# Last unit and feed-forward end: y's first parts a step earlier, norms spread over steps, last norm in two halves

## The diff under test

In step LAST, the first half of y for chunk 0 is split into its high and low parts during part 1, and both halves for chunk 2 get their high parts ahead of the token transposes. VectorE's `residual` loses its normalisation (now `attn_scale`), and residual, middle statistics and middle normalisation of sequence 0 are attached to later gating products; those of sequence 1 to later tiles, with the transposes one tile later. The final additions of sequence 0 come after tile 0 of sequence 1. The last norm is computed for two halves of the tokens, its scaling goes to ScalarE (`scale * x + less`), and all four additions are VectorE's. The store waits on one semaphore.

```diff
--- before.py
+++ after.py
@@ -215,7 +215,7 @@
 
         f_lowh, f_lowl, f_up = sem("f_lowh"), sem("f_lowl"), sem("f_up")
         f_silu, f_g, f_hi, f_lo, f_down = sem("f_silu"), sem("f_g"), sem("f_hi"), sem("f_lo"), sem("f_down")
-        f_low2, f_w2, s_finp = sem("f_low2"), sem("f_w2"), sem("s_finp")
+        f_low2, f_w2, s_scaled = sem("f_low2"), sem("f_w2"), sem("s_scaled")
         n_tile = table((b, o) for b in range(BATCH) for o in range(OT))
 
         def xp_order():
@@ -243,7 +243,7 @@
                         order += [("T", 1, kt) for kt in range(KT)]
             return order
 
-        T_MID1 = 7
+        T_MID1 = 8
         XP = xp_order()
         XP_AT = {what: n for n, what in enumerate(XP)}
 
@@ -449,10 +449,7 @@
 
             def store(b):
                 for j in range(NC):
-                    if b and j < 2:
-                        sp.wait_ge(s_finp, j + 1)
-                    else:
-                        sp.wait_ge(s_fin, j + 1 if b == 0 else NC + j - 1)
+                    sp.wait_ge(s_fin, NC * b + j + 1)
                     sp.dma_start(out[b, j * P:(j + 1) * P, :], acc[:, b, j, :]).then_inc(s_out, 16)
             while cursor[0] < len(STREAM):
                 load_slice()
@@ -523,9 +520,7 @@
             def norm_scale(what):
                 n = NORMS[what]
                 pool.wait_ge(s_mv, NC * n)
-                if what == ("fin", 1):
-                    pool.wait_ge(s_nrm, NC)
-                elif n > 1:
+                if n > 1:
                     pool.wait_ge(s_xn, n - 1)
                     if what == ("in", 1):
                         pool.wait_ge(s_xna, 2)
@@ -533,6 +528,17 @@
                 pool.wait_ge(s_lne, n)
                 pool.tensor_tensor(lnr[:, 1, :], lnr[:, 0, :], half_neg[:, 0:NC], ALU.pow).then_inc(s_lnr, 1)
 
+            def last_scale(half):
+
+                n = NORMS["fin", 1] + half
+                at = slice(2 * half, 2 * half + 2)
+                pool.wait_ge(s_mv, NC * NORMS["fin", 1] - 2 + 2 * half)
+                if half == 0:
+                    pool.wait_ge(s_nrm, NC)
+                pool.tensor_scalar(lnr[:, 0, at], mv[:, at, 1], EPS, None, ALU.add).then_inc(s_lne, 1)
+                pool.wait_ge(s_lne, n)
+                pool.tensor_tensor(lnr[:, 1, at], lnr[:, 0, at], half_neg[:, 0:2], ALU.pow).then_inc(s_lnr, 1)
+
             def ahead_of(what):
                 n = RING.index(what) + SW
                 return RING[min(n, RING.index(("w3", 0, 0)))]
@@ -543,12 +549,15 @@
                 if c < 2:
                     for n, s in enumerate(ring):
                         advance(ahead_of(s))
+                        if (t, c, n) == (LAST, 1, 1):
+                            y_low(w, 0, 0)
                         if n == 1 and v is not None:
                             decayed(v, c)
                 else:
                     a, z = O_AT[c]
                     if w is not None:
-                        y_low(w, a, 0)
+                        if (t, c) != (LAST, 2):
+                            y_low(w, a, 0)
                         y_low(w, a, 1)
                     for n, s in enumerate(ring):
                         advance(ahead_of(s))
@@ -579,20 +588,18 @@
             for b in range(BATCH):
                 advance(("A", b, 0))
                 for o in range(OT):
+                    advance(("aux", b, o))
                     if b and o == 1:
                         norm_scale(("fin", 0))
-                    advance(("aux", b, o))
                     if o:
                         advance(("w2", b, o - 1))
-                    if b == 0 and o == 2:
+                    if b == 0 and o == 3:
                         norm_scale(("attn", 1))
-                    if b == 0 and o == 4:
+                    if b == 0 and o == 6:
                         norm_scale(("mid", 1))
                 advance(("w2", b, OT - 1))
-            norm_scale(("fin", 1))
-            for j in range(2):
-                pool.wait_ge(s_nrm, NC + j + 1)
-                pool.tensor_tensor(acc[:, 1, j, :], x_ch[:, 2, j, :], acc[:, 1, j, :], ALU.add).then_inc(s_finp, 1)
+            for half in range(2):
+                last_scale(half)
 
         @block.scalar
         def _(act):
@@ -713,8 +720,9 @@
                 ring = [s for s in step_slices(t, c) if s[0] != "out"]
                 follows = next_chunk(t, c)
                 a, z = O_AT[c] if c >= 2 and w is not None else (None, None)
-                if a is not None:
-                    y_high(w, a, 0)
+                if a is not None and (t, c) != (LAST, 3):
+                    if (t, c) != (LAST, 2):
+                        y_high(w, a, 0)
                     y_high(w, a, 1)
                 waiting = []
                 parts = min(4, len(ring))
@@ -725,6 +733,8 @@
                     else:
                         gate_silu(w, s[2])
                     advance(ahead_of(s))
+                    if (t, c, n) == (LAST, 1, 1):
+                        y_high(w, 0, 0)
                     if n == 0 and v is not None and c == 0:
                         keep_b(v)
                     if a is not None:
@@ -852,6 +862,8 @@
             step(LAST, 0)
             step(LAST, 1)
             step(LAST, 2)
+            y_high(NU - 1, O_AT[3][0], 0)
+            y_high(NU - 1, O_AT[3][0], 1)
             for kt in range(KT):
                 token_high(("mid", 0), kt, xp_bank(("T", 0, kt)))
             step(LAST, 3)
@@ -886,6 +898,9 @@
                     if b == 0 and o == T_MID1:
                         for kt in range(KT):
                             token_high(("mid", 1), kt, xp_bank(("T", 1, kt)))
+            for j in range(NC):
+                act.wait_ge(s_less, 2 + j // 2)
+                act.activation(x_ch[:, 2, j, :], bank[3 + j][:], ACT.Identity, bias=less[:, j:j + 1], scale=lnr[:, 1, j:j + 1]).then_inc(s_scaled, 1)
 
         @block.vector
         def _(dve):
@@ -1167,8 +1182,10 @@
             def attn_norm(b):
                 stats(("attn", b), lambda j: acc[:, b, j, :])
 
+            def attn_scale(b):
+                normalise(("attn", b), lambda j: acc[:, b, j, :], lambda j: acc[:, b, j, :])
+
             def residual(b):
-                normalise(("attn", b), lambda j: acc[:, b, j, :], lambda j: acc[:, b, j, :])
                 dve.wait_ge(s_xres[b], 16 * NC)
                 dve.wait_ge(s_xn, NORMS["attn", b])
                 for j in range(NC):
@@ -1187,12 +1204,14 @@
                     dve.wait_ge(s_acc, n_acc[NU - 2, NC - 1])
                     attn_norm(0)
                 if n == 3:
-                    residual(0)
+                    attn_scale(0)
 
             def tail1(n):
                 if n == 0:
+                    residual(0)
+                if n == 1:
                     mid_norm(0)
-                if n == 2:
+                if n == 3:
                     mid_out(0)
 
             step(LAST, 0, tail0)
@@ -1236,15 +1255,31 @@
                     return bank[3 + j][:]
                 return of
 
-            def final(b):
+            def final_scale(b):
                 stats(("fin", b), final_source(b))
                 dve.wait_ge(s_lnr, NORMS["fin", b])
                 for j in range(NC):
-                    last = dve.tensor_scalar(x_ch[:, 1 + b, j, :], bank[3 + j][:], mv[:, j, 0:1], lnr[:, 1, j:j + 1], ALU.subtract, ALU.mult)
-                    last.then_inc(s_nrm, 1)
-                for j in range(2 * b, NC):
-                    dve.wait_ge(s_nrm, NC * b + j + 1)
-                    dve.tensor_tensor(acc[:, b, j, :], x_ch[:, 1 + b, j, :], acc[:, b, j, :], ALU.add).then_inc(s_fin, 1)
+                    dve.tensor_scalar(x_ch[:, 1 + b, j, :], bank[3 + j][:], mv[:, j, 0:1], lnr[:, 1, j:j + 1], ALU.subtract, ALU.mult).then_inc(s_nrm, 1)
+
+            def final_add(b, j):
+                dve.wait_ge(*((s_nrm, j + 1) if b == 0 else (s_scaled, j + 1)))
+                dve.tensor_tensor(acc[:, b, j, :], x_ch[:, 1 + b, j, :], acc[:, b, j, :], ALU.add).then_inc(s_fin, 1)
+
+            def last_part(half):
+                source = final_source(1)
+                n = NC * (NORMS["fin", 1] - 1)
+                for j in (2 * half, 2 * half + 1):
+                    dve.bn_stats(stat[:, j, :], source(j)).then_inc(s_bn, 1)
+                if half == 0:
+                    dve.wait_ge(s_lnr, NORMS["fin", 0])
+                for j in (2 * half, 2 * half + 1):
+                    dve.wait_ge(s_bn, n + j + 1)
+                    dve.bn_aggr(mv[:, j, :], stat[:, j, :]).then_inc(s_mv, 1)
+
+            def last_less(half):
+                at = slice(2 * half, 2 * half + 2)
+                dve.wait_ge(s_lnr, NORMS["fin", 1] + half)
+                dve.scalar_tensor_tensor(less[:, at], mv[:, at, 0], -1.0, lnr[:, 1, at], op0=ALU.mult, op1=ALU.mult).then_inc(s_less, 1)
 
             low_low(0)
             for b in range(BATCH):
@@ -1252,20 +1287,31 @@
                     if b == 0 and o == 0:
```

(17 more changed lines are left out.)

## The program it belongs to

```python
def _L0_attn_ref(h, in_proj_w, conv_w, conv_b, dt_bias, D, norm_w, out_proj_w):
    proj = h @ in_proj_w.T
    gate, xBC, dt = jnp.split(proj, [INTER, INTER + CONV_DIM], axis=-1)      # INTER 8192
    xBC = silu(depthwise conv of 4 taps over time (xBC) + conv_b)
    x, Bm, Cm = split(xBC)                       # 128 heads x 64, 8 groups x 128 states
    y = _ssd(x, Bm, Cm, D, dt, dt_bias)          # chunked selective scan, chunks of 128
    yg_g = (y * silu(gate)).reshape(Bsz, S, 8, 1024)
    rstd = rsqrt(mean(square(yg_g), -1) + 1e-5)
    return (yg_g * rstd).reshape(Bsz, S, INTER) * norm_w @ out_proj_w.T

def _L0_ffn_ref(x, ...):                         # 512 -> 1376 -> 512, each linear with a rank-16 part
    g = silu(lora_linear(x, w1, A1, B1)) * lora_linear(x, w3, A3, B3)
    return lora_linear(g, w2, A2, B2)            # base + 2 * low-rank

x = hidden_states                                # (2, 512, 512) float32
x = x + layernorm(attn(layernorm(x)))            # "attn" norm after, "in" norm before
x = x + layernorm(ffn(layernorm(x)))             # "fin" norm after, "mid" norm before
```

## The kernel as it stood

| what | us |
|---|---|
| median of 3 runs | 1897.21 (1895.02 to 1898.83) |
| the profiled execution | 1892.6 |
| its span | 1890.8 |
| TensorE busy | 1809.1 (96%) |
| VectorE busy | 1373.0 (73%) |
| ScalarE busy | 1301.4 (69%) |
| GpSimd busy | 787.7 (42%) |
| TensorE busy in 1600 to 1640 us | 33.40 of 40.00, granted clock 0.93 |
| TensorE busy in 1800 to 1840 us | 40.00 of 40.00, granted clock 1.00 |
| TensorE busy in 1875 to 1891 us | 4.93 of 16.00, granted clock 0.77 |

### Its profile

The page is one execution under the profiler, slowest core; times in us unless marked ns, Lnnn a source line. Parts: engine busy times, 40 slices in busy tenths (PEclk is TensorE's granted clock), DMA queues, the critical chain, the costliest instruction groups (busy, mean ns, idle before and its releaser), DMA issues.

```text
span 1890.8 us, 27981 instructions
## 1 busy us (share of the span) xinstructions
PE 1809.1 (96%) x9906; PEld 1467.1 (78%) x9906; DVE 1373.0 (73%) x2141; ACT 1301.4 (69%) x2528; POOL 787.7 (42%) x611
## 2 busy tenths in 40 slices
PE   6878999999999999999999999999999998899997
PEld 5657888888878888787878787888888877677786
DVE  4677877787778778887787788868787878535423
ACT  4877778786868676867787687867777775333342
POOL 2322525343434343434444343444343424355453
PEclk9999999999999999999999999999999999999999
DMA  3335433343334343534352325243533353133342
GB/s 123 139 105 189 126 117 100 123 134 112 95 124 148 106 121 101 170 101 126 101 170 89 122 80 171 81 134 93 172 99 133 93 167 100 41 92 104 110 130 67
DMA packets 134105, 222.68 MB, mean 118 GB/s; under 512 B 11600, under 2 KB 65616, under 8 KB 125520
## 3 DMA queue, kind: packets, MB, share of 16 engines
q1 hardware_dynamic: 133968, 220.91, 37.2%
HBM read 215.62 MB, written 5.24 MB: 117 GB/s over the span
## 4 chain that ended last, share of the span: by engine, by line
PE 78%; ACT 11%; DVE 4%; issue 3%; POOL 2%; DMA 1%; SPq 0%; DVEq 0%; ACTq 0%; POOLq 0%
PE bank L1318 21%; PE bank L1320 20%; PE bank L1319 20%; ACT pm L679 5%; PE bank L1375 5%; PE bank L1385 4%; PE bank L1357 3%; PE bank L1367 3%; ACT sg L709 1%; ACT sw_h L610 1%; POOL yT_l L513 1%; ACT L665 1%; ACT x_ch L660 1%; DMA raw<-w_stream 1%; PE bank L1343 1%
## 5 line engine op out<-in xcount | busy, mean ns | idle before, releaser
L476 POOL TENSOR_TENSOR sw_l<-raw,sw_h 128x512 fp32r<-128x512 f32 x334 | 433.7, 1304 | 802.0 <-ACT sw_h L610 801.8
L1318 PE MATMUL bank<-xT_h,sw_h 128*128 128x512 f32 x1336 | 546.7, 409 | 9.5 <-DVE x_ch L992 3.9
L1320 PE MATMUL bank<-xT_l,sw_h 128*128 128x512 f32 x1336 | 524.2, 392 | 0.0
L1319 PE MATMUL bank<-xT_h,sw_l 128*128 128x512 f32 x1336 | 523.9, 392 | 0.0
L904 DVE SCALAR_TENSOR_TENSOR x_ch<-bank,cpar,x_ch 128x511 f32<-128x511 f32 (+2 forms) x384 | 286.8, 748 | 115.0 <-ACT x_ch L660 105.9
L679 ACT ACTIVATE pm<-pm,gs 128x128 f32<-128x128 f32 x1024 | 320.2, 394 | 0.0
L1318 PEld LDWEIGHTS bank<-xT_h,sw_h 128*128 128x128 f32 x1336 | 253.3, 190 | 72.8 <-issue 16.5
L1319 PEld LDWEIGHTS bank<-xT_h,sw_l 128*128 128x128 f32 x1336 | 253.4, 190 | 56.1 <-issue 6.9
L1320 PEld LDWEIGHTS bank<-xT_l,sw_h 128*128 128x128 f32 x1336 | 253.0, 189 | 55.3
L1318 PE MATMUL bank<-wo_h,yT_h 128*128 128x512 f32 x600 | 241.7, 403 | 16.5 <-POOL yT_l L513 12.7
L660 ACT ACTIVATE x_ch<-bank,cpar 128x512 f32<-128x512 f32 x128 | 99.3, 776 | 198.5 <-PE bank L1320 198.4
(11 more groups left out here) (114 smaller groups left out, 2530.0 us busy)
## 6 DMA issues: line engine op xcount, KB each, us to landing
raw<-w_stream SPq DMA_DIRECT2D x352, 256.0 KB, 4.8
pm<-css SPq DMA_DIRECT2D x64, 1024.0 KB, 4.8
ebc<-ecs SPq DMA_DIRECT2D x96, 256.0 KB, 4.9
raw<-f_stream SPq DMA_DIRECT2D x91, 256.0 KB, 2.8
acc<-x_in SPq DMA_DIRECT2D x8, 256.0 KB, 5.0
gsd<-acc SPq DMA_DIRECT2D x2, 1024.0 KB, 4.9
gs<-gsd SPq DMA_DIRECT2D x16, 128.0 KB, 4.5
x_ch<-x_in SPq DMA_DIRECT2D x8, 256.0 KB, 5.6
```

What stands on the lines that cost most here:

```text
L476: pool.tensor_tensor(sw_l[:, d, :], src, sw_h[:, d, :].bitcast(fp32), ALU.subtract).then_inc(s_lo, 1)
L1318: pe.matmul(to, lh, rh, start=first, stop=False)
L1319: pe.matmul(to, ll, rh, start=False, stop=False)
L1320: return pe.matmul(to, lh, rl, start=False, stop=last)
```

## On the chip

The kernel needs nearly the same time, 0.3% less.

The changed kernel takes 1890.12 us (median of 20 runs, 1885.52 to 1895.09), the kernel before 1895.56 us beside it (median of 20, 1891.52 to 1900.27). The ratio is 0.997 with a 95% interval of 0.9963 to 0.9978: 5.4 us faster, between 4.2 and 7.0.

A forecast was written before the change was run, and what follows sets the result against it. TensorE was taken to decide up to the last feed-forward tile, then a chain of small VectorE and GpSimd steps. Gains of 2.7 + 1.3 + 2.4 + 1.6 = 8.0 us gave 1889.2 us from 1897.21, range 1884.5 to 1894.0.

The forecast's parts named there:

- Feed-forward: Feed-forward of sequence 1: GpSimd no longer stands in the middle norm while the next weights are due; 2.4 us of TensorE wait goes.
- End: From the last lnr: VectorE's 2.96 and 0.96 us become a small product, two ScalarE scalings and one addition; about 1.6 us gained.
- Second yT_l wait: Last unit: TensorE's second wait for yT_l goes, but the sums of squares behind it move up about half; 1.3 us gained.
- Gate and first half of y: Last unit: gate 7 starts without a wait, y's first half is ready early, two TensorE waits become one; 2.7 us gained.
- The way to the other side: Sequence 1's feed-forward: late additions delay store and weights, some 6 us at each of two tiles, ending at 1901; slower 0.03.

## Looking back

### Why the prediction was right, and the step of it that failed

The prediction made 8.0 us out of four parts: 2.7 + 1.3 in the last unit, 2.4 in the feed-forward, 1.6 at the end. The traces gave 5.3, and the runs 5.4 (4.2 to 7.0). The time that it named, 1889.2 us, lies only 0.9 us below the measured 1890.12, and part of that is luck: it was counted down from 1897.21 us, the median of 3 runs, while 20 runs of the same kernel gave 1895.56.

**Main cause of the outcome.** In the profiled execution two edits carry it. GpSimd no longer stands in the middle norm of sequence 1 while TensorE needs weights: the 2.4 us wait goes, and with that edit alone the stretch from the second sum of squares to the last tile became 2.8 us shorter (213.12 for 215.91). And the last norm in two halves, scaled on ScalarE, makes the end 2.4 us shorter: alone 10.25 for 12.68 us. The larger rearrangement, in the last unit, gave 0.53 us in the profiled execution, and 2.1 us with those edits alone in an execution whose clock fell once less. It gave so little since GpSimd's subtractions, moved beside VectorE's work, cost 2.08 us there.

**Feed-forward, forecast 2.4 us: right.** The stretch fell by 2.36 us. Before, GpSimd waited 6.67 us for the statistics of this norm and made the weights' low parts only then, for which TensorE waited 2.37 us:

```profile
1711.78 0.23 POOL L532 TENSOR_SCALAR lnr<-mv 128x4 f32<-128x4 f32 x1 [6.67 <-DVE mv L1083]
```

```profile
1714.92 0.47 PE L1318 MATMUL bank<-xT_h,sw_h 128*128 128x512 f32 x1 [2.37 <-POOL sw_l L476]
```

Now the norm is asked for two tiles after its statistics, and that wait of TensorE is gone.

**End, forecast 1.6 us: right in mechanism, too small.** It was 2.39. From the last lnr, the norm's scale, to the last addition's end 4.56 us became 2.74, so 1.82. Both sides of this were counted short. Of before, the last addition was read from the chain of waits as 0.96 us, but the timeline has two additions of VectorE, 1.64 us:

```profile
1886.50 1.64 DVE L1247 TENSOR_TENSOR acc<-x_ch,acc 128x512 f32<-128x512 f32 x2
```

Of the change, ScalarE's two scalings took 1.45 us where twice 0.58 was counted, and two additions, 1.36 us, stand at the end instead of one of at most 0.96. GpSimd's inverse square root for two columns takes 0.72 us where four took 1.04, and reaches its end 0.36 us earlier; the stores' end gives 0.2. These last two were not in the forecast.

**Second yT_l wait, forecast 1.3 us: right.** From the last transposes to the second sum of squares 8.84 us became 7.66, so 1.18. TensorE starts the product at once, and then waits 1.52 us for the second reduction, so that about half of the old wait of 2.63 us is won, as was forecast.

**Gate and first half of y, forecast 2.7 us: wrong.** This is the step that failed. In the kernel before, TensorE waited 3.9 us ahead of gate 7, its product for the last of the last unit's eight gatings, until VectorE had read an earlier product, and then 2.65 us for y's low part; the two waits were to become one shorter one. They became one of 5.46 us, and a new one of 1.74 us for the reduction came behind it, so 0.6 us more than before. The first sum of squares came only 0.98 us earlier, mostly because one stretch of TensorE at half its clock (below) lay ahead of it instead of two, and by the transposes even that was lost to another one. The step took over the durations of before for VectorE and followed gate 7 alone. But behind the last gating VectorE has the two reductions that the sum of squares needs, and the middle normalisation now lies right ahead of them. Before, VectorE stood idle for 1.74 us there, waiting for the squares:

```profile
1639.51 1.94 DVE L998 TENSOR_REDUCE ssum<-sg 128x128 f32<-128x1024 f32 x1 [1.74 <-ACT sg L709]
```

With the durations of before, this gap is about what VectorE could win. But the edit put GpSimd's two subtractions for y beside VectorE's additions and normalisation, which grew from 4.46 to 5.18 and from 1.92 to 2.89 us, so 1.69 together. With these two subtractions cut to two columns the additions took 4.08 us, the normalisation 1.91, and the first sum came 3.06 us earlier than before (19.41 for 22.47), a little more than was forecast. So contention between these two subtractions and VectorE took 2.08 us of this step, more than the 1.7 us by which it missed.

The Trainium skill has the rule in SBUF — State Buffer, section Who interferes with whom: a VectorE instruction with two SBUF inputs contends with a GpSimd instruction that reads SBUF. The additions have two such inputs, and the traces agree: 5.18 us with all of GpSimd's subtractions beside them, 4.08 without the one for y, 2.48 without any of full size.

Transfers are not what stretched VectorE. These windows (us, busy us of PE, PEld, DVE, ACT and POOL, granted clock, DMA share, GB/s) are the normalisation in the change, 2.89 us with no transfer beside it; the scalings with the low parts of y and of the first weights cut, 1.94 us with a DMA share of 0.57; and the additions of sequence 1 in the kernel before, which took 2.50 us with no GpSimd work and a share of 0.24:

```profile
1637.17:1639.99 2.82, 1.07 (x3) 0.88 (x4) 2.81 (x5) 1.40 (x3) 1.27 (x1) 0.50 0.00 0
```

```profile
1626.61:1628.47 1.86, 1.86 (x10) 1.54 (x9) 1.86 (x4) 0.25 (x2) 0.20 (x1) 1.00 0.57 189
```

```profile
1706.41:1708.91 2.50, 2.50 (x13) 2.07 (x12) 2.50 (x4) 0.00 (x0) 0.00 (x0) 1.00 0.24 88
```

The same section of the Trainium skill says that DMA does not contend with a compute engine; these three rows agree with it.

**The clock.** The forecast had no term for it. Before, TensorE ran two stretches of seven or eight matmuls at half its clock in the last unit, behind its waits of 3.9 and 2.65 us; after, two again, behind 5.46 and 1.74 us. Seven matmuls 0.43 us apart instead of 0.23 cost 1.4 us. With the edits of the last unit alone the first stretch was longer, 11 matmuls, which only shortened the wait for the reduction to 1.10 us, and the second did not occur; in the four other traces with these edits it did, behind waits of 1.40 to 3.41 us for the reduction. Which of the two comes can't be told from these traces; it moves this stretch by 1.6 us, three times what the edits gave in the profiled execution of the change.

**The way to the other side: real, but harmless.** The late additions and the store do make VectorE wait 2.83 us for the second tile's weight of sequence 1, where the prediction counted some 6 us at each of two tiles:

```profile
1788.92 5.78 DVE L1266 TENSOR_TENSOR acc<-x_ch,acc 128x512 f32<-128x512 f32 x4
...
1798.14 0.69 DVE L1238 SCALAR_TENSOR_TENSOR raw<-bank,raw 128x512 f32<-128x512 f32 x1 [2.83 <-DMA raw<-f_stream]
```

The four additions take 5.78 us there, 3.10 before; GpSimd was busy for 5.56 us beside them, and for 0.75 before. TensorE does not wait for it in the changed kernel, since that tile's product comes a tile later. With the norms of sequence 1 put back it waited 0.33 and 0.83 us near there in one execution; with the edits of the last norm alone, where those norms are also at their old tiles, it did not, so what caused these waits stays open.

### To carry to other kernels

When work is moved on one engine, follow that engine's chain to the last thing another engine needs from it, not to the first: here the gating product moved up, and the reductions behind it hardly did. Price each moved operation by what will run beside it in its new place: here each GpSimd subtraction beside VectorE's scalings, normalisations or additions made these about 1 us longer. An in-order helper engine that waits for a result should be asked for it a tile later than the result is due: that was the cheapest gain here, five changed lines for 2.4 us.

### What the runs showed of the hardware

- VectorE's four 128x512 scalings took 1.94 us with no full-size subtraction of GpSimd's beside them, 2.89 or 3.02 with one, and 4.83 in the feed-forward with three. So one subtraction of 1.3 us costs VectorE about 0.95 to 1.1 us, and it falls on one instruction: one of four normalisations took 1515 ns, the median 540. Beside additions the subtraction itself grew to 1.74 us.
- It goes the other way too. With the low parts of y for chunk 0 and of the first weights cut, one GpSimd subtraction of only two columns took 2.18 us instead of 0.20, through nearly all of VectorE's additions, as its timeline shows:

```profile
1629.43 2.18 POOL L474 TENSOR_TENSOR sw_l<-raw,sw_h 128x2 fp32r<-128x2 f32 x1 [2.52 <-ACT sw_h L624]
1631.57 0.19 POOL L514 TENSOR_TENSOR yT_l<-x_ch,yT_h 128x2 fp32r<-128x2 f32 x1
```

- The same wait was followed by full clock in one execution and by half in another (2.4 us for sw_l: full before, half in the change with the norms of sequence 1 put back). A single profile can thus show a stretch some 1.5 us longer or shorter for a reason that these traces don't show.
- ScalarE's scaling straight from PSUM, with a bias and a scale for each partition, took 1.45 us for two in the changed kernel, where VectorE's four took 2.96 before: no faster for one, but VectorE can add meanwhile.
